# Norms of the cross attention and the FFN on VectorE, and two gate panels quantised in the channel mix of an RWKV, cross-attention and BitLinear block

## What was changed

- The normalisation of the cross attention and of the FFN is a tensor_scalar (subtract the mean, multiply by the scale) on VectorE instead of an activation of ScalarE. GpSimd's scales lose the negated mean and its product: two instructions for a tile instead of four.
- The gate weight's sum, mean and inverse are computed ahead of key step 8; those of the other two weights come after the first row tile of values 3, where all three came after the second. VectorE splits panel O0 ahead of these means instead of behind them.
- Gate panels 0 and 1 are loaded behind VAL3 and behind magnitude panel 8, and are scaled and clamped by VectorE at key steps 10 and 11. They go to buffers of their own. Two panels (2, 3) instead of two (0, 1) are then quantised early in the attention, and four instead of six within its steps.
- Panel 2, which takes the place of panel 0 at the end of the channel mix, is scaled ahead of tile 2 and clamped behind the last normalisation, instead of both ahead of tile 3.

```diff
     ln_mv = small("ln_mv", [P, 2, TT, 2])
-    ln_sc = small("ln_sc", [P, 2, 4, TT])
+    ln_sc = small("ln_sc", [P, 2, 2, TT])
     nm = small("nm", [P, SLOTS // 2, 2, 4])
...
     hT2, at = fixed("ff_hT", [P, IT, P], BF16, at)
-    assert max(at, kv_end) <= nc.sbuf_usable_end, (at, kv_end, nc.sbuf_usable_end)
+    wg_first = [fixed(f"ff_wg_first{i}", [P, KT, D], BF16, kv_end + i * KT * D * 2)[0] for i in range(FFQ_FIRST)]
+    assert max(at, kv_end + FFQ_FIRST * KT * D * 2) <= nc.sbuf_usable_end, (at, kv_end, nc.sbuf_usable_end)
...
-    AFTER_KEY = [[("m", 6)], [("w", VAL1)], [("w", KEY3)], [("w", VAL2)], [("m", 7)], [("w", VAL3)], [("m", 8)],
-                 [("m", 9)], [("m", 10)], [("m", 11)], [("w", Q0)], [("w", Q1), ("w", O0)]]
+    AFTER_KEY = [[("m", 6)], [("w", VAL1)], [("w", KEY3)], [("w", VAL2)], [("m", 7)], [("w", VAL3), ("f", 0)],
+                 [("m", 8), ("f", 1)], [("m", 9)], [("m", 10)], [("m", 11)], [("w", Q0)], [("w", Q1), ("w", O0)]]
     stream += [e for es in AFTER_KEY for e in es] + [("w", O1)]
-    assert len(stream) == len(split_order) + 3 * NI and len(AFTER_KEY) == IT - KT
-    stream += [("f", i) for i in range(3 * NI)]
+    assert len(stream) == len(split_order) + 3 * NI + FFQ_FIRST and len(AFTER_KEY) == IT - KT
+    stream += [("f", i) for i in range(FFQ_FIRST, 3 * NI)]
     raw_at = {e: i for i, e in enumerate(stream)}
...
         n = i % NI
+        if i < FFQ_FIRST:
+            return wg_first[i][:, :, :]
         if i < 2 * NI:
...
-            def layernorm_scales(which, groups, stat, chain):
-                for a, b in groups:
-                    m, var = ln_mv[:, which, a:b, 0], ln_mv[:, which, a:b, 1]
-                    s = [ln_sc[:, which, i, a:b] for i in range(4)]
-                    pool.wait_ge(stat, 2 * b)
-                    chain.mark(g.tensor_tensor(s[2], var, eps[:, 0, a:b], ALU.add))
-                    chain.mark(g.tensor_tensor(s[3], zero[:, a:b], m, ALU.subtract))
-                    chain.settle()
-                    chain.mark(g.tensor_tensor(s[0], s[2], half[:, a:b], ALU.pow))
-                    chain.settle()
-                    chain.mark(g.tensor_tensor(s[1], s[3], s[0], ALU.mult))
             def quantised(i):
...
-                pool.wait_ge(*panel_used[FF_AFTER[i // NI]])
+                if i >= FFQ_FIRST:
+                    pool.wait_ge(*panel_used[FF_AFTER[i // NI]])
                 pool.wait_ge(clamp_done, i + 1)
...
+            for f in range(FFQ_FIRST):
+                quantised(f)
+            def layernorm_scales(which, groups, stat, chain):
+                for a, b in groups:
+                    var = ln_mv[:, which, a:b, 1]
+                    s = [ln_sc[:, which, i, a:b] for i in range(2)]
+                    pool.wait_ge(stat, 2 * b)
+                    chain.mark(g.tensor_tensor(s[1], var, eps[:, 0, a:b], ALU.add))
+                    chain.settle()
+                    chain.mark(g.tensor_tensor(s[0], s[1], half[:, a:b], ALU.pow))
             layernorm_scales(0, LN_GROUPS, xa_stats, Chain(pool, xa_scales))
-            quantised(0)
+            quantised(FFQ_FIRST)
...
                 g.tensor_tensor(xt[:, 1 + tt, :], xt[:, 1 + tt, :], bo[:, :], ALU.add).then_inc(bo_done, 1)
-            for f in range(1, FFQ_EARLY):
+            for f in range(FFQ_FIRST + 1, FFQ_EARLY):
                 quantised(f)
...
                 for kind, n in AFTER_KEY[m - KT] if m >= KT else ():
-                    weight_high(n) if kind == "w" else magnitudes(n)
+                    if kind == "w":
+                        weight_high(n)
+                    elif kind == "m":
+                        magnitudes(n)
                 if m == KT - 1:
...
-            for gi, (a, b) in enumerate(LN_GROUPS):
-                act.wait_ge(xa_scales, 4 * (gi + 1))
-                for tt in range(a, b):
-                    s.activation(xa_xl[:, tt, :], xt[:, 1 + tt, :], ACT.Identity, bias=ln_sc[:, 0, 1, tt:tt + 1],
-                                 scale=ln_sc[:, 0, 0, tt:tt + 1]).then_inc(xa_norm_done, 1)
             for k in range(KT):
...
                 act.wait_ge(raw_in[home[j]], 16 * loads[j])
-                act.wait_ge(mean_done, 1)
+                act.wait_ge(mean_done, 2)
                 s.activation(w, w, ACT.Identity, bias=magic[:, :],
...
-            def ff_normalise(tt):
-                act.wait_ge(ff_scales, 4 * (tt + 1))
-                s.activation(ff_xl[:, tt, :], xt[:, 1 + tt, :], ACT.Identity, bias=ln_sc[:, 1, 1, tt:tt + 1],
-                             scale=ln_sc[:, 1, 0, tt:tt + 1]).then_inc(ff_norm_done, 1)
             def ff_scale_x(tt):
...
             for tt in range(TT):
-                ff_normalise(tt)
                 if tt in (1, 2):
...
+            def quantise_up(i):
+                j = raw_at[("f", i)]
+                w = raw[home[j]][:, :, :]
+                dve.wait_ge(raw_in[home[j]], 16 * loads[j])
+                dve.wait_ge(mean_done, 1 if i < NI else 2)
+                v.tensor_scalar(w, w, mean[:, i // NI, 1:2], MAGIC, ALU.mult, ALU.add).then_inc(up_done, 1)
+            def quantise_clamp(i):
+                w = raw[home[raw_at[("f", i)]]][:, :, :]
+                if i < FFQ_VECTOR:
+                    dve.wait_ge(up_done, i + 1)
+                else:
+                    dve.wait_ge(late_up, i - FFQ_VECTOR + 1)
+                v.tensor_scalar(w, w, MAGIC - 1.0, MAGIC + 1.0, ALU.max, ALU.min).then_inc(clamp_done, 1)
+            mlink = Chain(dve, mean_link)
+            def magnitude_sum(n):
+                dve.wait_ge(mag_done, NI * (n + 1))
+                v.tensor_reduce(sums[:, n, 4:5], sums[:, n, 0:4], AX_X, ALU.add).then_inc(sums_done, 1)
+            def means(a, b):
+                mlink.mark(v.tensor_scalar(mean[:, a:b, 0], pMean[:, a:b], 1.0 / (D * INNER), FLOOR, ALU.mult, ALU.max))
+                mlink.settle()
+                mlink.mark(v.tensor_scalar(mean[:, a:b, 2], mean[:, a:b, 0], 1.0 / 127.0, None, ALU.mult))
+                v.reciprocal(mean[:, a:b, 1], mean[:, a:b, 0]).then_inc(mean_done, 1)
+            magnitude_sum(0)
             for m in range(IT):
+                if m == 2 * KT:
+                    dve.wait_ge(total_done, 1)
+                    means(0, 1)
                 cm_relu(m)
...
                         weight_low(n)
+                    elif kind == "f":
+                        quantise_up(n)
+                        quantise_clamp(n)
                 if m % KT:
...
-            for n in range(3):
-                dve.wait_ge(mag_done, NI * (n + 1))
-                v.tensor_reduce(sums[:, n, 4:5], sums[:, n, 0:4], AX_X, ALU.add).then_inc(sums_done, 1)
-            mlink = Chain(dve, mean_link)
+            magnitude_sum(1)
+            magnitude_sum(2)
             weight_low(Q1)
+            weight_low(O0)
             dve.wait_ge(total_done, 3)
-            mlink.mark(v.tensor_scalar(mean[:, :, 0], pMean[:, 0:3], 1.0 / (D * INNER), FLOOR, ALU.mult, ALU.max))
-            mlink.settle()
-            mlink.mark(v.tensor_scalar(mean[:, :, 2], mean[:, :, 0], 1.0 / 127.0, None, ALU.mult))
-            v.reciprocal(mean[:, :, 1], mean[:, :, 0]).then_inc(mean_done, 1)
-            weight_low(O0)
+            means(1, 3)
...
-            def quantise_up(i):
-                j = raw_at[("f", i)]
-                w = raw[home[j]][:, :, :]
-                dve.wait_ge(raw_in[home[j]], 16 * loads[j])
-                dve.wait_ge(mean_done, 1)
-                v.tensor_scalar(w, w, mean[:, i // NI, 1:2], MAGIC, ALU.mult, ALU.add).then_inc(up_done, 1)
-            def quantise_clamp(i):
-                w = raw[home[raw_at[("f", i)]]][:, :, :]
-                if i < FFQ_VECTOR:
-                    dve.wait_ge(up_done, i + 1)
-                else:
-                    dve.wait_ge(late_up, i - FFQ_VECTOR + 1)
-                v.tensor_scalar(w, w, MAGIC - 1.0, MAGIC + 1.0, ALU.max, ALU.min).then_inc(clamp_done, 1)
+            def xa_normalise(tt):
+                dve.wait_ge(xa_scales, 2 * (tt + 1))
+                v.tensor_scalar(xa_xl[:, tt, :], xt[:, 1 + tt, :], ln_mv[:, 0, tt, 0:1], ln_sc[:, 0, 0, tt:tt + 1],
+                                ALU.subtract, ALU.mult).then_inc(xa_norm_done, 1)
...
             for tt in range(TT):
-                if tt == TT - 1:
-                    quantise_up(0)
-                    quantise_clamp(0)
+                if tt == TT - 2:
+                    quantise_up(FFQ_FIRST)
                 dve.wait_ge(val_done, tt + 1)
...
                 v.tensor_tensor(cm_acc[tt], gate[:, tt, :], cm_acc[tt], ALU.mult).then_inc(gv_done, 1)
+                if tt:
+                    xa_normalise(tt - 1)
                 dve.wait_ge(base_done, tt + 1)
...
                         ln_statistics(0, range(a, b), xa_stat)
+            xa_normalise(TT - 1)
+            quantise_clamp(FFQ_FIRST)
             for k in range(KT):
...
             mlink.settle()
-            for f in range(1, FFQ_EARLY):
```

(23 more changed lines are left out.)

## The program it belongs to

```python
def _layernorm(x, axis=-1, eps=1e-05):
    m = jnp.mean(x, axis=axis, keepdims=True)
    v = jnp.var(x, axis=axis, keepdims=True)
    return (x - m) / jnp.sqrt(v + eps)
...
# x: (2, 2048, 512), ctx_768: (2, 128, 384)
# time mix (rmsnorm, shift, wkv scan), then the channel mix:
    h = rmsnorm(x, ln2_w)
    sh = shift(h)
    xk = h * time_mix_k2 + sh * (1 - time_mix_k2)
    xr = h * time_mix_r2 + sh * (1 - time_mix_r2)
    k2 = jnp.square(jax.nn.relu(xk @ W_key2))          # W_key2 (512, 2048)
    r2 = jax.nn.sigmoid(xr @ W_recept2)
    return x + r2 * (k2 @ W_value2)                    # W_value2 (2048, 512)
...
# cross attention, 16 heads of 64, then the FFN:
def _weight_quant(w):
    scale = 1.0 / jnp.clip(jnp.mean(jnp.abs(w)), 1e-05)
    wq = jnp.clip(jnp.round(w * scale), -1.0, 1.0) / scale
    return w + jax.lax.stop_gradient(wq - w)
def _act_quant(x):
    scale = 127.0 / jnp.clip(jnp.max(jnp.abs(x), axis=-1, keepdims=True), 1e-05)
    xq = jnp.clip(jnp.round(x * scale), -128.0, 127.0) / scale
    return x + jax.lax.stop_gradient(xq - x)
def _bitlinear(x, w):
    return jnp.einsum('bsi,oi->bso', _act_quant(x), _weight_quant(w))
gate = jax.nn.silu(_bitlinear(x, w_gate))
up = _bitlinear(x, w_up)
return _bitlinear(gate * up, w_down)                   # three weights of 512 x 2048
...
x = x + attn(_layernorm(x)); x = x + xattn(_layernorm(x)); x = x + ffn(_layernorm(x))
```

## The kernel as it stood

| | before |
|---|---|
| time, median of 3 runs | 437.12 us (435.95 to 437.5) |
| profiled execution: its time, and its span | 436.6 us, 434.8 us |
| spans of the 8 cores | 432.7 to 434.8 us |
| PE / DVE / ACT / POOL busy, share of the span | 91% / 73% / 54% / 30% |
| chain that ended last | PE 59%, DVE 20%, ACT 7%, issue 7%, POOL 5% |
| granted TensorE clock, mean of the slowest core | 0.909 |

### One profiled run, no edit

One profiled execution on the slowest core, in us unless ns is written; L12 is line 12 of the kernel. 1 busy time (PEld: TensorE's weight loads), 2 busy tenths in 40 slices (PEclk: granted clock), 3 DMA queues, 4 the chain that ended last, 5 costly groups with the idle time before them and its releaser, 6 DMA issues.

```text
span 434.8 us, 5152 instructions; the slowest of 8 cores (432.7 to 434.8 us)
## 1 busy us (share of the span) xinstructions
PE 397.7 (91%) x1810; PEld 296.0 (68%) x1810; DVE 316.6 (73%) x546; ACT 236.3 (54%) x436; POOL 128.6 (30%) x150
## 2 busy tenths in 40 slices
PE   0489999999999989999999999969996989999996
PEld 0367888888888458888888888837885547744542
DVE  4698999875999987978555155568757874768663
ACT  1868997746233328447431464035358993536661
POOL 3153036220122350440000000046775662523110
PEclk9989999999999999888888888878888889999999
DMA  7876009903066307453805997211945562000001
GB/s 185 266 197 200 1 19 285 308 38 96 0 151 190 96 2 207 152 149 92 281 15 148 307 269 275 74 41 54 228 108 149 140 192 100 0 2 0 26 24 48
DMA packets 27784, 55.58 MB, mean 128 GB/s; under 512 B 1264, under 2 KB 1648, under 8 KB 27760
## 3 DMA queue, kind: packets, MB, share of 16 engines
q1 hardware_dynamic: 27760, 55.27, 44.3%
HBM read 54.22 MB, written 1.05 MB: 127 GB/s over the span
## 4 chain that ended last, share of the span: by engine, by line
PE 59%; DVE 20%; ACT 7%; issue 7%; POOL 5%; DMA 1%; SPq 0%; POOLq 0%; DVEq 0%; ACTq 0%
PE ps L1824 10%; PE ps L1754 8%; PE ps L1882 6%; PE ps L1614 4%; PE ps L1619 4%; PE ps L1615 4%; PE ps L1758 4%; PE ps L1935 4%; PE ps L1799 3%; DVE tm_ab L1189 2%; PE ps L2021 2%; PE ps L1903 2%; PE ps L1924 2%; DVE tm_xi L1210 2%; PE ps L1911 1%
## 5 line engine op out<-in xcount | busy, mean ns | idle before, releaser
L1614 PE MATMUL ps<-tm_x_hi,w_hi 128*128 128x512 f32 x96 | 40.0, 417 | 5.4 <-ACT tm_x_hi L792 5.4
L1087 DVE TENSOR_TENSOR w_lo<-raw,w_hi 128x2048 fp32r<-128x2048 f32 x15 | 36.7, 2449 | 7.1 <-ACT w_hi L738 7.1
L1615 PE MATMUL ps<-tm_x_hi,w_lo 128*128 128x512 f32 x96 | 39.2, 409 | 0.0
L738 ACT ACTIVATE w_hi<-raw 128x2048 fp32r<-128x2048 f32 x15 | 28.7, 1920 | 11.5 <-PE ps L1824 4.9
L665 POOL TENSOR_TENSOR ln_sc<-ln_mv,eps 128x1 f32<-128x1 f32 x8 | 2.5, 310 | 103.9 <-DVE ln_mv L1380 103.9
L817 ACT ACTIVATE raw<-raw 128x2048 f32<-128x2048 f32 x12 | 23.0, 1914 | 16.7 <-DMA raw<-in_w_down 16.7
L1754 PE MATMUL ps<-cm_x_hi,w_hi 128*128 128x512 f32 x64 | 27.9, 436 | 0.0
L1824 PE MATMUL ps<-w_hi,cm_k_hi 128*128 128x512 f32 x64 | 27.8, 434 | 0.0
L1824 PE MATMUL ps<-w_lo,cm_k_hi 128*128 128x512 f32 x64 | 27.7, 433 | 0.0
L1824 PE MATMUL ps<-w_hi,cm_k_lo 128*128 128x512 f32 x64 | 27.7, 433 | 0.0
L1754 PE MATMUL ps<-cm_x_hi,w_lo 128*128 128x512 f32 x64 | 27.7, 432 | 0.0
(11 more groups left out here) (238 smaller groups left out, 1089.1 us busy)
## 6 DMA issues: line engine op xcount, KB each, us to landing
raw<-in_w_gate SPq DMA_DIRECT2D x8, 1024.0 KB, 7.2
raw<-in_w_up SPq DMA_DIRECT2D x8, 1024.0 KB, 6.8
raw<-in_w_down SPq DMA_DIRECT2D x8, 1024.0 KB, 8.0
raw<-in_w_key SPq DMA_DIRECT2D x5, 1024.0 KB, 7.9
raw<-in_w_value SPq DMA_DIRECT2D x5, 1024.0 KB, 10.3
tm_xi<-in_x SPq DMA_DIRECT2D x2, 1024.0 KB, 12.0
raw<-in_w_q SPq DMA_DIRECT2D x2, 1024.0 KB, 9.2
raw<-in_w_o SPq DMA_DIRECT2D x2, 1024.0 KB, 7.7
```

The lines of the kernel that those rows point to most:

```text
L738: s.activation(w_hi[n % RING][:, :, :], raw[home[i]][:, :, :], ACT.Copy).then_inc(hi_done, 1)
L1087: v.tensor_tensor(w_lo[n % RING][:, :, :], raw[home[i]][:, :, :], w_hi[n % RING][:, :, :].bitcast(F32), ALU.subtract).then_inc(lo_done, 1)
L1614: mm(out[:, 0:N[c]], w_hi[i][:, k, cols], xh[k], start=k == 0, stop=False)
L1615: mm(out[:, 0:N[c]], w_lo[i][:, k, cols], xh[k], start=False, stop=False)
```

## A guess before measuring

TensorE was taken to bound the channel mix, VectorE's serial chain its end, ScalarE and VectorE the middle of the attention; -5.0 + 5.9 - 3.0 - 2.3 = -4.4 us, from 437.1 to 432.7 us, range 428.5 to 438.5 us.

## On the chip

The edit cost 0.54% of the run time.

The change made the kernel slower by half a per cent: 438.79 us median (438.1 us the lowest) against 437.0 us before, ratio 1.0054 with a 95% interval of 1.0036 to 1.0071. The profiled execution took 439.5 us, and its slowest core has a span of 437.7 us where the one before had 434.8 us. Over all its executions the 68 cores at a mean granted clock of about 0.92 have a median span of 435.7 us; the eight cores of the one execution that was profiled before, all near 0.92, have one of 433.4 us.

The account below looks back on a forecast made before the run.

Parts of the forecast that it names:

- Stall of TensorE before key step 14: Channel mix: gate panel 1, scaled and clamped ahead of relu 12, delays it to near 256 us; TensorE stalls 5.9 us.
- Attention: Attention: two panels fewer quantised, one ScalarE raise (1.98 us) and VectorE's one scaling and two clamps saved; 3.0 us less.
- FFN: FFN start: first silu no longer stands behind ScalarE's normalisation of tile 3; 2.3 us less.
- Gain at the end of the channel mix: VectorE's chain: earlier means, O0 split done, clamp off the path, shorter scale and norm; last transposes 5.0 us earlier.
- The rival that was named: Later loads wait for buffers stalled steps free; stall about 11 us, attention gives nothing, near 441 us; slower 0.14.

## Afterwards

### Why the prediction was wrong

**The main cause.** The two gate panels, loaded into the channel mix, made TensorE wait there, and this cost more than all the rest of the change gained. With the two panels taken out of the channel mix and all else kept, a core at a granted clock of 0.92 took 428.6 us, against 436.4 us for the changed kernel and 433.1 us for the kernel before on the same chip (medians of cores): the panels cost 7.8 us, the rest gained 4.5 us. At 0.98 they cost 9.3 us against a gain of 3.7 us.

**Two ways to the wait.** Scaling and clamping a tile that is already in SBUF at the same two places of VectorE's program, 5.0 us of work, left the time where it was (417.99 against 417.75 us), as VectorE did it in idle time. In the changed kernel this work had to wait for its loads. First, VectorE waited in program order for panel 1 (landed at 251.83 us), with 2.5 us of scale and clamp, two low parts and relu 12 behind it; relu 12 began at 257.21 us, where TensorE wanted key step 14 at 250.26 us. Second, the DMA queues were busy for 0.94 to 0.99 of that stretch already before the change, so 2 MB more pushed the magnitude panels back (panel 8 from 244.07 to 249.05 us, panel 10 from 251.33 to 259.19 us), and ScalarE takes those in order ahead of its high parts, which VectorE's low parts and relus wait for.

With the loads and casts kept and VectorE's part of them left out, a core at 0.98 took 420.4 us: 5.2 of the 9.3 us are there with the loads alone. At 0.92 the same kernel took 431.1 us, 2.5 of 7.8 us, but on two cores only, and two cores of another chip took 433.6 us. The changed kernel's trace at 0.92 agrees with the smaller figure: high part 11 ended at 251.57 us, and with a low part (0.61 us) and a relu (0.69 us) behind it TensorE could have gone on near 252.9 us, 2.6 us late; this is an estimate. So at 0.92 what VectorE's part adds is probably the larger share, and at 0.98 the two are about equal. Putting panel 1 behind relu 12 gave 3.2 us back at 0.92, and 0.4 us at 0.98 on the same chip.

What VectorE's part adds is not its wait in order alone. Scale and clamp also keep the raw buffer busy: gate panel 0 held it for 4.9 us after landing, and the load of magnitude panel 9, which takes this buffer, was issued at 249.36 us, as soon as it was free; with VectorE's part left out the buffer was free 1.9 us after landing. What bandwidth and what the buffers cost wasn't separated.

**Step by step.** The forecast was -4.4 us; between the two traces it is +2.9 us.

- Stall of TensorE before key step 14, forecast 5.9 us: the mechanism was right, the place right to the step, the size wrong. This is the step that failed: it is the largest miss of the sum. By the end of values 2 the kernel was 9.7 us behind. Step 14 began at 257.95 us, 7.7 us late instead of 5.9, mostly because panel 1 landed 0.5 us later than assumed, and the two low parts took 2.98 us instead of 1.29 us while GpSimd cast the panel. And step 14 then took 5.13 us instead of 3.15 us, as the granted clock was 0.54 behind the wait; the sum had nothing for this 2.0 us. Of the 7.2 us of waits 1.1 us came already ahead of step 13, for relu 11 behind gate panel 0, which the sum did not have either.
- Attention, forecast -3.0 us: -1.2 us. Up to about 328 us before and 333 us after, the attention is TensorE's (35.0 us from its start in both), so the work of the panels that were taken out there had cost nothing. In the part that ScalarE and VectorE bound, ScalarE lost one raise of 2 us, but VectorE gained its scale: that of FFN panel 5, the second of the up weight (333.80 us, 1.28 us), with its clamp (335.66 us, 1.71 us) right ahead of a maximum that ScalarE waited for. The two panels' work was counted without asking in which part of the attention it lay.
- FFN, forecast -2.3 us: -0.4 us. The first silu (the activation of the gate's product) was to be freed from ScalarE's normalisation of the last tile ahead of it, and it did come 2.9 us earlier behind the last matmul of the attention's output (0.9 instead of 3.8 us). But TensorE had filled most of the gap with products for its other banks: it waited 0.8 us for that silu. That wait went, and 0.4 us more for a product and 0.6 us for a ScalarE copy came in its place.
- Gain at the end of the channel mix, forecast -5.0 us (means one tile earlier, O0 split ahead, the clamp off the path, a shorter norm): -5.1 us in the traces, from the end of values 2 to the last transposes, and without the two panels this stage is as short (19.3 us). The size is right, the parts are not, so some luck is in it. VectorE began the first tile 4.6 us behind the end of values 2 instead of 9.6 us, which is the whole gain; from there to the last transposes it took 14.0 us, and 14.1 us before. So the clamp off the path and the shorter norm gave nothing that shows, with the norm now in VectorE's own chain. The means came 2.8 us earlier, not 3.15: the split of O0 was not done by then, it ended at 283.1 us, 0.7 us behind TensorE's sums.

The waits of TensorE in the FFN, without the two that are the same in both (1.5 us for the copy of the transposed product, 0.2 us for GpSimd); before from 377 us, then after from 380 us:

```profile
PE ps L1990 <- ACT ff_S L1023: 0.8, 1, 0.8
PE ps L1994 <- DVE ff_G L1515: 0.7, 1, 0.7
```

```profile
PE ps L2020 <- DVE ff_G L1537: 1.1, 1, 1.1
PE ps L1999 <- ACT ff_hT L1034: 0.6, 1, 0.6
```

The stall was 3.8 us larger than forecast, the gains of attention and FFN 1.8 and 1.9 us smaller; neither the stall alone nor the two gains alone would have turned the sign (with only the one or the other corrected the forecast's sum is -0.6 or -0.7 us). The two gains were put down by what an engine beside TensorE no longer did, and not by a wait that it took off TensorE. The rival that was named, a stall of about 11 us and nothing from the attention (near 441 us), came nearer to the 438.8 us than the forecast did; that later loads wait for buffers is seen at one load, that of magnitude panel 9, and not shown for each of them.

### What to carry to other kernels

Work that fits into an engine's idle time is free only if what it reads is there: put ahead of anything that another engine waits for, it brings its load's landing time with it. Before more loads go into a stretch, read the DMA share of that stretch, not of the span; at 0.94 to 0.99 each megabyte pushes back all that is behind it. And count a gain by the wait it takes off the engine that bounds that stage: a silu 2.9 us earlier on ScalarE left the FFN 0.4 us shorter.

### What the runs showed of the hardware

- Behind a wait of 6.1 us TensorE restarted at 1.2 GHz: 512-column matmuls started 0.43 us apart instead of 0.26 us, for 5 us. The Trainium skill, "TensorE: Matmul & The Clock Gate", section "What's actually happening", says that the idle array is throttled by default and activity releases it; the trace agrees (granted clock 0.54 behind the wait, 0.81 again from 263 us).
- Pairs of neighbouring cores ran at one of two levels, whatever the kernel, in one and the same execution: for instance the changed kernel with cores 0 to 5 at 0.98 (423.5 to 425.7 us) and cores 6 and 7 at 0.92 (435.6 and 436.2 us). In a stretch of the channel mix where TensorE never waits (263 to 276 us of that execution) the granted clock is 0.81 on core 6 and 1.00 on core 4. The Trainium skill, the same page, section "Seeing it yourself", tells of a peak-current limit that takes a whole die to 13/16 of 2.4 GHz; the 0.81 of the rows agrees with the 13/16, but two cores of a die had it while the other two had not. The change's price differs between the levels: 3.3 us at 0.92, 5.6 us at 0.98.
- Beside GpSimd's cast of a panel (2.26 us instead of 1.90 us) VectorE's square of a 128x512 tile took 1.47 us instead of 0.69 us (it began at 248.41 us and ended 0.55 us behind the cast's end at 249.33 us), and two low parts 2.98 us instead of 1.29 us. The Trainium skill, "SBUF — State Buffer", section "SBUF: two separate sides", says that the two engines share a port pair as an exclusive lock, taken by a VectorE operation with two SBUF inputs beside a GpSimd operation that reads SBUF; the rows agree.
